# Residual loads and stores of a Fourier-filter kernel in units of two tiles

### What does this kernel compute?

```python
def reference_block(x, w1, b1, w2, b2, wr):                  # x: 8 x 256 x 128 x 128, f32
    xf = fftshift(fft2(x, norm='ortho'))
    center = abs(xf).mean(axis=1)[:, 61:68, 61:68].reshape(B, 49)
    params = relu(center @ w1 + b1) @ w2 + b2                # one 7x7 kernel for each image
    kern = aniso_kernels(params)
    filt = depthwise_conv(concat([xf.real, xf.imag]), kern)  # 7x7, same padding, in frequency space
    rr, ii = einsum('bchw,oc->bohw', filt_real, wr), einsum('bchw,oc->bohw', filt_imag, wr)
    return ifft2(ifftshift(complex(rr, ii)), norm='ortho').real + x
```

### What does the change do?

Two neighbouring tiles of `res` form a unit. A unit is loaded with one transfer of 1 MB and stored with one of 1 MB, and has one load semaphore and one store semaphore. `load_res` is called at even tiles only; the store is issued behind the second of the unit's two additions; the ring, the lead of 12 tiles and all arithmetic stay.

```diff
-        xm_in = [sem(f"xm_in{i}") for i in range(RS)]
-        stored = [sem(f"stored{i}") for i in range(RS)]
+        xm_in = [sem(f"xm_in{i}") for i in range(RS // 2)]
+        stored = [sem(f"stored{i}") for i in range(RS // 2)]
...
             def load_res(t):
+
                 if t >= RS:
-                    sp.wait_ge(stored[t % RS], 16 * (t // RS))
+                    sp.wait_ge(stored[t % RS // 2], 16 * (t // RS))
...
-                sp.dma_start(res[:, t % RS, :, :], xm_d[t // TILES, :, n:n + ROWS, :]).then_inc(xm_in[t % RS], 16)
+                sp.dma_start(res[:, t % RS:t % RS + 2, :, :].rearrange("p t n o -> p (t n) o"),
+                             xm_d[t // TILES, :, n:n + 2 * ROWS, :]).then_inc(xm_in[t % RS // 2], 16)
...
-                    for t in range(RS // 2):
+                    for t in range(0, RS // 2, 2):
                         load_res(t)
...
-            for t in range(RS // 2, RS):
+            for t in range(RS // 2, RS, 2):
                 load_res(t)
...
-                if RS <= t + 12 < TOTAL:
+                if t % 2 == 0 and RS <= t + 12 < TOTAL:
                     load_res(t + 12)
...
                 nc.gpsimd.tensor_tensor(v, v, zs[:, t % ZS, :, :], ALU.add).then_inc(r_add, 1)
-                pool.wait_ge(r_add, t + 1)
-                n = ROWS * (t % TILES)
-                pool.dma_start(out[t // TILES, :, n:n + ROWS, :], v).then_inc(stored[t % RS], 16)
-            for s in range(RS):
+                if t % 2 == 1:
+                    pool.wait_ge(r_add, t + 1)
+                    n = ROWS * (t % TILES - 1)
+                    unit = res[:, t % RS - 1:t % RS + 1, :, :].rearrange("p t n o -> p (t n) o")
+                    pool.dma_start(out[t // TILES, :, n:n + 2 * ROWS, :], unit).then_inc(stored[t % RS // 2], 16)
+            for s in range(RS // 2):
                 pool.wait_ge(stored[s], 16 * (TOTAL // RS))
...
-                    for t in range(8 * chunk, 8 * chunk + 8):
-                        dve.wait_ge(xm_in[t % RS], 16 * (t // RS + 1))
+                    for t in range(8 * chunk, 8 * chunk + 8, 2):
+                        dve.wait_ge(xm_in[t % RS // 2], 16 * (t // RS + 1))
```

### Where does the old version spend its time?

One profiled execution on the slowest core, in us unless ns is written; L12 is line 12 of the kernel. 1 busy time (PEld: TensorE's weight loads), 2 busy tenths in 40 slices (PEclk: granted clock), 3 DMA queues, 4 the chain that ended last, 5 costly groups with the idle time before them and its releaser, 6 DMA issues.

```text
span 1741.7 us, 35879 instructions
## 1 busy us (share of the span) xinstructions
PE 1677.2 (96%) x14658; PEld 1215.6 (70%) x14658; DVE 1024.4 (59%) x2205; ACT 596.1 (34%) x1017; POOL 758.5 (44%) x516
## 2 busy tenths in 40 slices
PE   5788999999999999999999999999999999999995
PEld 1446777777777777777777767777777777777774
DVE  0225776457744677447755477646774478755552
ACT  1342333333243333433333333333334333332221
POOL 0003435545443544444454443454544355555555
PEclk8899999999999999999999999999999999999998
DMA  9984899888898988989898889988889777788863
GB/s 372 409 326 171 312 347 358 296 325 314 327 371 293 335 321 333 343 280 349 339 330 322 311 305 351 356 304 310 327 326 364 260 253 263 275 289 301 299 236 133
DMA packets 149580, 541.51 MB, mean 311 GB/s; under 512 B 17394, under 2 KB 17657, under 8 KB 149418
## 3 DMA queue, kind: packets, MB, share of 16 engines
q1 hardware_dynamic: 112554, 404.99, 65.1%
q0 software_dynamic: 36864, 134.23, 19.6%
HBM read 404.94 MB, written 134.22 MB: 310 GB/s over the span
## 4 chain that ended last, share of the span: by engine, by line
PE 92%; SPq 2%; ACT 2%; DMA 2%; issue 1%; DVE 1%; POOL 1%; DVEq 0%; POOLq 0%
PE ps L478 52%; PE ps L507 8%; PE ps L528 8%; PE ps L495 7%; PE ps L440 5%; PE ps L577 3%; PE ps L467 1%; PE ps L633 1%; DMA xn<-in_xn 1%; SPq L362 1%; PE ps L569 1%; PE ps L451 1%; PE ps L642 1%; SPq L388 1%; POOL res L418 1%
## 5 line engine op out<-in xcount | busy, mean ns | idle before, releaser
L418 POOL TENSOR_TENSOR res<-res,zs 128x1024 f32<-128x1024 f32 x256 | 611.5, 2389 | 894.3 <-DVE res L994 599.8
L478 PE MATMUL ps<-wrt_sb,xc 128*128 128x256 f32 x4096 | 975.5, 387 | 0.0
L478 PEld LDWEIGHTS ps<-wrt_sb,xc 128*128 128x128 f32 x4096 | 757.2, 191 | 170.6 <-issue 65.7
L994 DVE TENSOR_TENSOR res<-res,ps 128x512 f32<-128x512 f32 x512 | 317.5, 682 | 390.1 <-PE ps L528 390.1
L680 ACT ACTIVATE zs<-ps 128x512 f32<-128x512 f32 x512 | 305.5, 597 | 688.0 <-PE ps L478 686.5
L981 DVE SCALAR_TENSOR_TENSOR zs<-zs,wt,ps 128x256 f32<-128x256 f32 x1024 | 412.4, 475 | 205.5 <-PE ps L507 204.9
L421 POOL DMA_DIRECT2D out<-res x256 | 146.8, 574 | 80.8 <-POOL res L418 69.2
L528 PEld LDWEIGHTS ps<-comb_sb,turned 32*128 32x128 f32 x4096 | 126.3, 186 | 45.9 <-issue 45.1
L528 PE MATMUL ps<-comb_sb,turned 32*128 32x128 f32 x4096 | 150.8, 283 | 3.4 <-DVE res L994 2.8
L507 PE MATMUL ps<-dsb,expand_sb 8*128 8x256 f32 x2048 | 147.0, 401 | 3.5 <-issue 2.0
L680 ACT ACTIVATE dsb<-ps 128x512 f32<-128x512 f32 x144 | 86.0, 597 | 159.5 <-PE ps L495 103.6
(11 more groups left out here) (123 smaller groups left out, 662.7 us busy)
## 6 DMA issues: line engine op xcount, KB each, us to landing
xc<-in_xc SPq DMA_DIRECT2D x256, 512.0 KB, 5.2
res<-in_xm SPq DMA_DIRECT2D x256, 512.0 KB, 6.7
out<-res POOLq DMA_DIRECT2D x256, 512.0 KB, 6.9
xn<-in_xn SPq DMA_DIRECT2D x224, 512.0 KB, 8.3
res<-in_xn SPq DMA_DIRECT2D x32, 512.0 KB, 14.2
fold_sb<-in_fold SPq DMA_DIRECT2D x1, 448.0 KB
spread_m_sb<-in_spread_m SPq DMA_DIRECT2D x1, 448.0 KB
comb_sb<-in_comb SPq DMA_DIRECT2D x1, 256.0 KB
```

The source lines that it names most:

```text
L418: nc.gpsimd.tensor_tensor(v, v, zs[:, t % ZS, :, :], ALU.add).then_inc(r_add, 1)
L478: last = mm(ps[:, pair, C * i:C * (i + 1)], xc[:, t % XS, h, P * n:P * (n + 1)], wrt_sb[:, h, :], start=(h == 0), stop=(h == CH - 1))
L994: tt(rows, rows, ps[:, 2 + i, :].rearrange("p (n o) -> p n o", o=OG), ALU.add).then_inc(gam_add, 1)
```

### How long did it take before?

| What | Before |
|---|---|
| time, median of 3 runs (lowest, highest) | 1744.1 us (1742.94, 1746.6) |
| time of the profiled execution | 1743.48 us |
| its span in the trace | 1741.7 us |
| TensorE busy, share of the span | 1677.2 us, 96% |
| VectorE busy | 1024.4 us, 59% |
| GpSimd busy | 758.5 us, 44% |
| share of TensorE in the chain that ended last | 92% |
| mean DMA rate | 311 GB/s |
| DMA packets | 149580 |
| mean granted TensorE clock | 0.981 of full speed |

### Did it help?

Run time went up by 1.8%.

| | Before | After |
|---|---|---|
| median, us (lowest, highest; runs) | 1744.24 (1742.94, 1746.6; 4) | 1776.8 (1773.01, 1778.4; 4) |
| profiled execution, its span in the trace | 1743.48, 1741.7 | 1778.4, 1776.6 |
| ratio after to before | | 1.0185, 95% interval 1.0171 to 1.0198 |

The change costs 32.6 us by the medians. Part 1 of the page after: TensorE has as many instructions as before and 12 us more busy time, GpSimd is busy 76 us less than its 758.5 us of before, and VectorE, whose program did not change, 45 us more than its 1024.4 us.

A forecast was written before the change was run, and what follows sets the result against it. The prediction took TensorE, 96% busy and 92% of the chain that ended last, to bound the kernel. It added 6 us for late transfers to 1744 us and nothing else, rounded down to 1749 us, range 1741 to 1761.

The forecast's parts named there:

- The direction: For the whole kernel, slower was held likeliest at 0.50, against same 0.33 and faster 0.17.
- The step that failed: No TensorE work is touched, so the change pays or costs only at transfers late for TensorE, or at the end.
- GpSimd's 128 missing stores: On GpSimd, each store saves some 0.57 us of issue; counted as nothing, as GpSimd is 44% busy and waits for others.
- The step on late transfers: In SyncE's queue, the wait covers both tiles; the critical `xn` piece lands 0 to 3 us later: six times about 1 us.
- The end: At the last store: it starts about 0.9 us sooner but carries twice the bytes; counted as 0.

### Why was the prediction wrong?

It forecast 1749 us, with a range of 1741 to 1761 us; the kernel took 1776.8 us. The direction held, the size did not, because the main cause was not in the sum.

**The step that failed.** The prediction held that the change could cost only where a transfer comes late for TensorE, or at the end, and it counted nothing for GpSimd's 128 missing stores, since GpSimd is busy only 44% of the span and waits for others. The main cause of the slowdown lies just there: the store's wait and issue had kept 0.90 us free between two additions, and VectorE used that gap. In these traces a VectorE instruction with two or more inputs, all of them in SBUF, did not run beside a GpSimd addition. With the store behind both additions they follow one another at once. An instruction that took 0.16 us takes 2.27 us and ends with the second addition; three instructions of the gamma correction take 5.46 us in place of 3.37; VectorE's busy time grew by 45 us with an unchanged program. Its results lie on the way to TensorE. Both traces have the same matmuls in the same order, and their starts, subtracted one by one, show where TensorE fell behind: 22.0 us at matmuls that wait for these results, directly or through ScalarE (9.1 us at `project`, 11.9 at `spread`, 1.0 at `gamma_spread`), and 8.8 us more in matmuls of `mix` that took 0.43 us from start to start in place of 0.22 us, at least part of them right behind such a wait. The additions paired in the kernel before, with every transfer at 512 KB, took 1777.56 us, 1.0177 of before: that alone makes nearly the whole loss.

The Trainium skill says this in "SBUF — State Buffer": by the section "Who interferes with whom" a VectorE instruction with two SBUF inputs contends with a GpSimd instruction that reads SBUF, and by the section "Summary: rules for kernel authors" the second one to issue is blocked until the first finishes. The trace agrees: the 2.27 us end within 0.02 us of the addition's end, and the VectorE instructions that weigh the mixed tiles (`zs`), which take one of their large operands from PSUM, take 3.22 us for eight in both kernels, though an addition runs beside the last of them.

**The step on late transfers: right in kind, too large in size.** The prediction said that SyncE's wait would cover both tiles, that the critical `xn` piece (data of the next image) would land 0 to 3 us later, and that this would cost about 1 us in each of six images, 6 us in the sum. In the middle of the span, where it read this, the piece landed 2.8 us later, counted from the first addition: the store was done no later (12.2 us after that start, 13.5 us before), but the piece, issued after a 1 MB load and two more transfers, took 11.53 us in place of 8.35. TensorE waited for `xn` in two images, not in six, and the steps for `xn` and `xc` are 4.0 us (2.5 + 1.5). Taking SyncE's longer wait away by loading one tile later brought the ratio from 1.0185 to 1.0130, some 10 us, with intervals that leave 2 to 17 us; in that trace the steps for `xn` and `xc` are gone, and the slowed matmuls come to some 4.6 us in place of 8.8. The two losses seem to hide one another in part: while TensorE is late for VectorE, the transfers have time. With a pause between the additions and nothing else the kernel stayed at 1.0182, since the time won at VectorE's instructions was lost to `xn` (25.1 us at the matmuls that read it, waits and slowed matmuls together). The pause itself lets each store leave some 1.2 us later, and no run shows how much of the 25.1 us is due to that.

**The end.** Counted as 0; it gained 3.1 us. From the start of TensorE's last group to the end of the span it was 17.5 us before (1724.16 to 1741.7) and 14.4 us after (1762.21 to 1776.6). The last store was issued 7.9 us after that start (9.2 us in the kernel before), and the span ended 6.5 us behind its issue (8.4 us), though it carried twice the bytes.

**Together.** 22.0 + 8.8 + 4.0 us and 3.2 us of smaller steps make the 38.0 us by which TensorE's last group is late; less 3.1 us at the end, that is the span's 34.9 us. With a pause put back between the additions and the load moved one tile later, transfers still at 1 MB, the kernel took 1752.51 us, 1.0034 of before: the transfer size itself is not what cost most of the time. Not tried: the changed kernel with VectorE's own instructions given another form, so that they could run beside the additions.

### What carries over to other kernels?

Before an instruction is taken out of an engine with time to spare, look at what other engines do in the moment that it fills: an issue between two GpSimd operations may be the only gap in which VectorE instructions with two SBUF operands get through. Signs in a trace are a tiny VectorE instruction of some microseconds that ends when a GpSimd instruction ends, and a VectorE whose busy time grows with an unchanged program. When two losses can hide one another, take each away alone and both together before dropping a theory: alone, the edit that cured the larger one gained nothing here.

### What did the runs show of the hardware?

- VectorE instructions whose inputs all lie in SBUF got through one by one where GpSimd's additions changed over: in the changed kernel one of two elements to a partition was done at 188.61 us (187.82 + 0.79), as the first addition ended at 188.59 (186.24 + 2.35, the median length of an addition), and the next one, of one element, waited for the whole second addition, to 190.92. So a row of such instructions can pay one addition each. In the kernel before, the 0.90 us between additions let the next two instructions run at their own length, 0.16 and 0.15 us. A reciprocal, with a single input, ran beside an addition in 0.16 us.
- A wait of 1.65 us on a busy TensorE was followed by a granted clock of 0.50, and matmuls took 0.43 us from start to start in place of 0.22 us, about 1.5 us lost on top of the wait. This came behind three of the six waits of this length in the changed kernel's trace.
- A store of 1 MB landed in 7.7 us, one of 512 KB in 6.9 us (medians, both under load): twice the bytes for 12% more time. What the change lost, it lost elsewhere.
